# Attention with residual and norm, all in split fp32: first tensors, first M, row sums and the end rearranged

### What is the reference?

```python
def _layernorm(x, axis=-1, eps=1e-05):
    m = jnp.mean(x, axis=axis, keepdims=True)
    v = jnp.var(x, axis=axis, keepdims=True)
    return (x - m) / jnp.sqrt(v + eps)
# x (2048, 256); adj (2048, 2048); Wq, Wk, Wv (256, 2048); Wout (2048, 256)
n, d = x.shape; h = Wq.shape[1] // d; scale = d ** (-0.5)      # h = 8
q, k, v = ((x @ W).reshape(h, n, d) for W in (Wq, Wk, Wv))
a = jnp.einsum('hnd,hmd->hnm', q, k) * scale + adj + adj
mask = adj == 0.0
a = jax.nn.softmax(jnp.where(mask, -1000000.0, a), axis=-1)
a = jnp.where(mask, 0.0, a)
out = jnp.einsum('hnm,hmd->hnd', a, v).transpose(1, 0, 2).reshape(n, h * d)
return _layernorm(x + out @ Wout, axis=-1)
```

### Which lines change?

The first Wk, Wq and x tensors are laid out in DRAM as contiguous blocks in the order in which they are loaded. The first M is computed slice by slice with its three products in turn, the second block's M after it, and the later Ms one half at a time; the first q no longer waits for M's low part before its high products. Ahead of the first M there are 8 and 2 warm-up matmuls; there were 10 and 2. GpSimd joins the masks only after all four bias tiles are made. The row sums of the probabilities are two 512-column products with a matrix of ones, from which VectorE picks the diagonal with the identity and a reduction. At the end the y products are ordered by row tile, the steps of the two tiles are interleaved on VectorE, and one tile is normalised on GpSimd.

```diff
-    wq_t = dram("wq_t", [P, T, d])
-    wk_t = dram("wk_t", [CP, P, 2, T, d])
+    wq_t = dram("wq_t", [T, P, d])
+    wk_first = dram("wk_first", [T, P, d])
+    wk_second = dram("wk_second", [P, T, d])
+    wk_t = dram("wk_t", [CP - 1, P, 2, T, d])
     wv = dram("wv", [CP, P, T * 2 * d])
     wout = dram("wout", [H, P, T, d])
-    x_t = dram("x_t", [PAIRS, P, T * 2 * R])
+    x_first = dram("x_first", [T, P, 2 * R])
+    x_t = dram("x_t", [PAIRS - 1, P, T * 2 * R])
...
+    WARM_UPS = 8
...
+        def m_product(c, blocks, out, a, b, e, t, **kw):
+            return pe.matmul(out.rearrange("p (k e) -> p k e", k=2)[:, blocks],
+                             (wq_hi, wq_lo)[a][:, e, t * P:(t + 1) * P], (wk_hi, wk_lo)[b][c % 2][:, blocks, e, :], **kw)
+        def stage_first_m(k):
+            blocks = slice(k, k + 1)
+            for e in range(T):
+                landed = T + 1 if k else e + 1
+                for a, b in ((0, 0), (1, 0), (0, 1)):
+                    pe.wait_ge((wq_hi_ready, wq_lo_ready)[a], e + 1)
+                    pe.wait_ge((wk_hi_ready, wk_lo_ready)[b], landed)
+                    for t in range(T):
+                        done = m_product(0, blocks, first_m(k)[:, t, :], a, b, e, t,
+                                         start=a == b == e == 0, stop=b == 1 and e == T - 1)
+            done.then_inc(second_filled if k else filled, 1)
         def stage_m(c):
             f = fill("m", c)
-            claim(f, 1)
-            for blocks in (slice(0, 1), slice(1, 2)) if c == 0 else (slice(0, 2),):
-                def landed(e):
-                    return next(n + 1 for n, (pair, part, es) in enumerate(wk_pieces)
-                                if pair == c and part == blocks and es.start <= e < es.stop)
-                def m_of(t):
-                    bank = ps_o[:, t, :] if blocks == slice(1, 2) else half_of(f, t)
-                    return bank.rearrange("p (k e) -> p k e", k=2)[:, blocks]
-                def product(t, a, b, e, **kw):
-                    return pe.matmul(m_of(t), (wq_hi, wq_lo)[a][:, e, t * P:(t + 1) * P],
-                                     (wk_hi, wk_lo)[b][c % 2][:, blocks, e, :], **kw)
-                for e in range(T):
-                    pe.wait_ge(wq_hi_ready, e + 1)
-                    pe.wait_ge(wk_hi_ready, landed(e))
-                    for t in range(T):
-                        product(t, 0, 0, e, start=e == 0, stop=False)
-                for e in range(T):
-                    pe.wait_ge(wq_lo_ready, e + 1)
-                    for t in range(T):
-                        product(t, 1, 0, e, start=False, stop=False)
-                for e in range(T):
-                    pe.wait_ge(wk_lo_ready, landed(e))
-                    for t in range(T):
-                        done = product(t, 0, 1, e, start=False, stop=e == T - 1)
-                if blocks == slice(1, 2):
-                    done.then_inc(second_filled, 1)
-                else:
-                    done.then_inc(filled, 1)
+            claim(f, 0)
+            for at, t in enumerate(halves_of(f)):
+                if at:
+                    claim(f, 1)
+                for a, b in ((0, 0), (1, 0), (0, 1)):
+                    pe.wait_ge((wk_hi_ready, wk_lo_ready)[b], c + T + 1)
+                    for e in range(T):
+                        done = m_product(c, slice(0, 2), half_of(f, t), a, b, e, t,
+                                         start=a == b == e == 0, stop=b == 1 and e == T - 1)
+            done.then_inc(filled, 1)
...
+            pe.wait_ge(block_hi_ready, 1)
             for e in range(T):
                 pe.wait_ge(first_xt_hi, e + 1)
-                for t in halves_of(f):
-                    for a in range(2):
+                for a in range(2):
+                    if a > e:
+                        pe.wait_ge(evicted, fill("m", 0) + 1)
+                    for t in halves_of(f):
                         pe.matmul(half_of(f, t), (m_hi, m_lo)[a][:, 0, e, t * P:(t + 1) * P],
                                   xt_cut(0, 0)[:, e, :], start=a == e == 0, stop=False)
...
-            for h in range(2):
-                for s in range(ST):
-                    at = 2 * (ST * h + s)
-                    for den in (den_hi, den_lo):
-                        done = pe.matmul(ps_m[:, at:at + 2], den[:, h, s * P:(s + 1) * P], ones_r[:, :],
-                                         start=den is den_hi, stop=den is den_lo)
+            for den in (den_hi, den_lo):
+                done = pe.matmul(ps_m[:, :], ones_r[:, :], den[:, :, :].rearrange("p h r -> p (h r)"),
+                                 start=den is den_hi, stop=den is den_lo)
...
             pe.wait_ge(wo_lo_ready, H)
             pe.wait_ge(evicted, fill("z", ITEMS - 1, 1) + 1)
-            pe.wait_ge(o_hi_ready, LAST + 1)
-            for s in range(ST):
-                for h in range(2):
-                    for b in range(2):
-                        last_y_product(s, h, 0, 0, b, start=b == 0, stop=False)
             pe.wait_ge(o_lo_ready, LAST + 1)
-            for s in range(ST):
-                for h in range(2):
-                    last_y_product(s, h, 0, 1, 0, start=False, stop=False)
+            for h in range(2):
+                for a, b in ((0, 0), (0, 1), (1, 0)):
+                    last_y_product(0, h, 0, a, b, start=a == b == 0, stop=False)
+            for b in range(2):
+                last_y_product(1, 0, 0, 0, b, start=b == 0, stop=False)
             pe.wait_ge(o_hi_ready, LAST + 2)
             for h in range(2):
                 for b in range(2):
                     last_y_product(0, h, 1, 0, b, start=False, stop=False)
+            last_y_product(1, 0, 0, 1, 0, start=False, stop=False)
+            last_y_product(1, 1, 0, 0, 0, start=True, stop=False)
             pe.wait_ge(o_lo_ready, LAST + 2)
             for h in range(2):
                 last_y_product(0, h, 1, 1, 0, start=False, stop=True).then_inc(y_ps, 1)
-            for h in range(2):
-                for b in range(2):
-                    last_y_product(1, h, 1, 0, b, start=False, stop=False)
-                last_y_product(1, h, 1, 1, 0, start=False, stop=True).then_inc(y_ps, 1)
+            for a, b in ((0, 0), (0, 1), (1, 0)):
+                done = last_y_product(1, 0, 1, a, b, start=False, stop=a == 1)
+            done.then_inc(y_ps, 1)
+            for e, a, b in ((0, 0, 1), (0, 1, 0), (1, 0, 0), (1, 0, 1), (1, 1, 0)):
+                done = last_y_product(1, 1, e, a, b, start=False, stop=e == a == 1)
+            done.then_inc(y_ps, 1)
         warm_up()
-        stage_m(0)
+        stage_first_m(0)
+        stage_first_m(1)
...
+        pool.wait_ge(bias_ready, CP)
         for c in range(CP):
             join_masks(c)
...
+        pool.wait_ge(rstd_ready, 1)
+        pool.tensor_scalar(acc[:, 0, :], acc[:, 0, :], moments[:, 0, 0:1], rstd[:, 0:1],
+                           ALU.subtract, ALU.mult).then_inc(normed[0], 1)
...
-        def invert_sums(p):
+        def pick_sums(p):
             dve.wait_ge(denom_ps, p + 1)
             if p:
-                dve.wait_ge(weight_ready, p)
-            dve.reciprocal(rdenom[:, :, :].rearrange("p h s -> p (h s)"),
-                           ps_m[:, 0:4 * ST].rearrange("p (s o) -> p s o", o=2)[:, :, 0]).then_inc(rdenom_ready, 1)
+                dve.wait_ge(rdenom_ready, p)
+            dve.tensor_tensor(den_diag[:, :, :], ps_m[:, :].rearrange("p (s q) -> p s q", q=P),
+                              ident[:, :].unsqueeze(1).to_broadcast([P, 2 * ST, P]), ALU.mult).then_inc(diag_ready, 1)
+        def invert_sums(p):
+            dve.wait_ge(diag_ready, p + 1)
+            dve.tensor_reduce(denom[:, :], den_diag[:, :, :], AX.X, ALU.add).then_inc(denom_ready, 1)
+            dve.wait_ge(denom_ready, p + 1)
+            dve.reciprocal(rdenom[:, :, :].rearrange("p h s -> p (h s)"), denom[:, :]).then_inc(rdenom_ready, 1)
...
+        def take_stats(s):
+            dve.wait_ge(y_added, 2 * ST * LAST + 2 * s + 2)
+            dve.bn_stats(stats[:, s, :], acc[:, s, :]).then_inc(stats_ready, 1)
+        def take_moments(s):
+            dve.wait_ge(stats_ready, s + 1)
+            dve.bn_aggr(moments[:, s, :], stats[:, s, :]).then_inc(moments_ready, 1)
+        def invert_std(s):
+            dve.wait_ge(std_ready, s + 1)
+            dve.reciprocal(rstd[:, s:s + 1], std[:, s:s + 1]).then_inc(rstd_ready, 1)
         def normalise():
-            for s in range(ST):
-                for h in range(2):
-                    add_last(s, h)
-                dve.wait_ge(y_added, 2 * ST * LAST + 2 * (s + 1))
-                dve.bn_stats(stats[:, s, :], acc[:, s, :]).then_inc(stats_ready, 1)
-                dve.wait_ge(stats_ready, s + 1)
-                dve.bn_aggr(moments[:, s, :], stats[:, s, :]).then_inc(moments_ready, 1)
-            for s in range(ST):
-                dve.wait_ge(std_ready, s + 1)
```

(81 more changed lines are left out.)

### What does the profiler show before the change?

One profiled execution on the slowest core, in us unless ns is written; L12 is line 12 of the kernel. 1 busy time (PEld: TensorE's weight loads), 2 busy tenths in 40 slices (PEclk: granted clock), 3 DMA queues, 4 the chain that ended last, 5 costly groups with the idle time before them and its releaser, 6 DMA issues.

```text
span 397.0 us, 5795 instructions; the slowest of 8 cores (395.3 to 397.0 us)
## 1 busy us (share of the span) xinstructions
PE 387.2 (98%) x1784; PEld 320.9 (81%) x1784; DVE 261.6 (66%) x304; ACT 167.2 (42%) x201; POOL 188.8 (48%) x115
## 2 busy tenths in 40 slices
PE   7999999999999999999999999999999999999993
PEld 7777888888888888888888888888888888888883
DVE  2778977789657485664647296753737486889634
ACT  3642432364433427244251726416160714576521
POOL 0378842459544518355361807538080722258310
PEclk9999999999999999999999999999999999999997
DMA  6992000010000001201000001201000000100000
GB/s 183 319 317 83 2 0 2 0 53 2 1 2 0 0 2 54 81 1 28 0 0 2 0 0 57 75 6 26 2 0 0 2 1 2 26 2 26 0 2 26
DMA packets 5212, 13.73 MB, mean 35 GB/s; under 512 B 576, under 2 KB 1344, under 8 KB 5184
## 3 DMA queue, kind: packets, MB, share of 16 engines
q1 hardware_dynamic: 4896, 13.11, 10.4%
q10 hardware_dynamic: 288, 0.26, 0.3%
HBM read 13.11 MB, written 0.26 MB: 34 GB/s over the span
## 4 chain that ended last, share of the span: by engine, by line
PE 94%; DMA 2%; DVE 2%; issue 1%; SPq 0%; ACT 0%; DVEq 0%; ACTq 0%
PE ps_ring L426 22%; PE ps_o L455 22%; PE ps_ring L400 21%; PE ps_ring L378 14%; PE ps_ring L390 7%; PE ps_o L545 2%; PE ps_ring L330 2%; DMA staging<-x_t 2%; PE ps_misc L540 1%; PE ps_ring L545 1%; PE ps_ring L359 1%; PE ps_misc L518 0%; PE ps_misc L511 0%; DVE acc L1224 0%; DVE logits L1111 0%
## 5 line engine op out<-in xcount | busy, mean ns | idle before, releaser
L979 POOL TENSOR_TENSOR logits<-logits,maxes 128x1024 f32<-128x1024 f32 x23 | 54.9, 2402 | 86.5 <-DVE keymax L1125 55.4
L794 ACT ACTIVATE z_hi<-ps_ring 128x1024 fp32r<-128x1024 f32 (+1 forms) x35 | 29.1, 853 | 104.8 <-PE ps_ring L426 104.8
L1095 DVE TENSOR_TENSOR qk_lo<-ps_ring,qk_hi 128x1024 fp32r<-128x1024 f32 (+1 forms) x34 | 34.6, 1033 | 50.4 <-ACT qk_hi L751 50.4
L1162 DVE TENSOR_TENSOR z_lo<-ps_ring,z_hi 128x1024 fp32r<-128x1024 f32 (+1 forms) x35 | 34.7, 1007 | 23.5 <-ACT z_hi L794 23.5
L1111 DVE TENSOR_TENSOR logits<-ps_ring,bias 128x1024 f32<-128x1024 f32 (+1 forms) x39 | 39.5, 1027 | 12.6 <-PE ps_ring L400 11.6
L751 ACT ACTIVATE qk_hi<-ps_ring 128x1024 fp32r<-128x1024 f32 (+1 forms) x34 | 28.9, 870 | 37.4 <-PE ps_ring L390 37.4
L1154 DVE TENSOR_TENSOR p_lo<-logits,p_hi 128x1024 fp32r<-128x1024 f32 x32 | 41.1, 1308 | 3.4 <-ACT logits L784 3.3
L426 PE MATMUL ps_ring<-p_hi,xa_hi 128*128 128x512 f32 x128 | 39.9, 393 | 0.0
L426 PE MATMUL ps_ring<-p_hi,xa_lo 128*128 128x512 f32 x128 | 39.5, 390 | 0.0
L1125 DVE TENSOR_TENSOR keymax<-keymax,logits 128x512 f32<-128x512 f32 x48 | 35.3, 735 | 6.4 <-DVE logits L1111 3.8
L779 ACT ACTIVATE p_hi<-logits 128x1024 fp32r<-128x1024 f32 x32 | 33.8, 1056 | 11.3 <-DVE logits L1149 7.1
(11 more groups left out here) (177 smaller groups left out, 719.2 us busy)
## 6 DMA issues: line engine op xcount, KB each, us to landing
bias<-adj_t SPq DMA_DIRECT2D x4, 512.0 KB, 12.5
wo_raw<-wout SPq DMA_DIRECT2D x8, 256.0 KB, 3.0
logits<-wv SPq DMA_DIRECT2D x4, 512.0 KB, 11.5
staging<-x_n SPq DMA_DIRECT2D x4, 512.0 KB, 3.6
logits<-wk_t SPq DMA_DIRECT2D x3, 512.0 KB, 9.3
staging<-x_t SPq DMA_DIRECT2D x3, 512.0 KB, 3.5
staging<-x_t SPq DMA_DIRECT2D x2, 256.0 KB, 6.6
wo_raw<-wq_t ACTq DMA_DIRECT2D x2, 128.0 KB, 5.8
```

The costliest lines, as they stand in the source:

```text
L979: pool.tensor_tensor(tile, tile, maxes[h][:, :].unsqueeze(1).to_broadcast([P, WIDE // R, R]), ALU.subtract).then_inc(shifted, 1)
L1095: done = dve.tensor_tensor(lo, ps[:, banks, :].rearrange("p t (h r) -> p t h r", h=2), hi, ALU.subtract)
L1162: done = dve.tensor_tensor(lo, ps[:, banks, :].rearrange("p t (k r) -> p t k r", k=2), hi, ALU.subtract)
```

### How long did it take before?

| | |
|---|---|
| median of 3 runs | 399.57 us (399.45 to 400.42) |
| the profiled execution's own time | 398.65 us |
| its span, slowest core | 397.0 us (cores 395.3 to 397.0) |
| TensorE matmul (PE) | 387.2 us busy, 98% |
| VectorE (DVE) | 261.6 us, 66% |
| GpSimd (POOL) | 188.8 us, 48% |
| ScalarE (ACT) | 167.2 us, 42% |
| granted TensorE clock, all cores | 0.995 to 0.997 of full |
| chain that ended last | PE 94%, DMA 2%, DVE 2% |
| HBM traffic | 13.11 MB read, 0.26 MB written |

### Faster or slower?

New time over old: 0.9943, so faster.

| | before | changed |
|---|---|---|
| median | 400.5 us (14 runs) | 397.71 us (14 runs) |
| ratio, with 95% interval | 1 | 0.9943 [0.9926, 0.9961] |
| profiled execution's own time | 398.65 us | 399.42 us |
| span of the slowest core | 397.0 us | 397.8 us (core 2) |
| span of the median core | 396.5 us | 395.2 us |

What follows compares the result with a forecast made beforehand. TensorE, busy 387.2 of 397.0 us, was taken to set the time. Savings of 0.6 + 0.1 + 0.4 + 1.3 + 0.4 = 2.8 us (0.7%) gave a predicted 396.8 us, range 395.6 to 398.4.

Steps and rivals of the forecast that it cites:

- Sums: Row sums: eight two-column products took 0.78 us, two wide ones take 0.45; saves 0.33 us, four times: 1.3 us.
- VectorE's work for the sums: Row sums: VectorE gets a product and a reduction of 128x512, estimated 1.4 us per pair, where it mostly idles.
- Masks: Bias operation beside GpSimd: with mask joining held back, TensorE's 0.45 us wait on VectorE should go: 0.4 us.
- The start: First M and q: M finished earlier, first q products waiting only for its high part, 0.6 us; contiguous tensors 0.1 at most.
- The end: Final VectorE steps: interleaving two row tiles hides about four handovers of about 0.09 us: 0.4 us; GpSimd's tile saves little.

### Why was the prediction right, and which of its terms were not?

**The outcome.** The forecast was 396.8 us, 0.7% faster, and the measured ratio was 0.9943 [0.9926, 0.9961], 0.57% faster at 397.71 us. Two parts carry the gain. The first is the form of the row sums: two 512-column products with a matrix of ones in place of eight two-column ones. Each of the four sums puts the stream of TensorE 0.47 us further ahead, 1.9 us in all; this was read in the changed kernel and again in the kernel before with nothing but the wide sums, whose median core ended 1.3 us earlier. TensorE is busy for 97 to 98% of the span, so what its stream loses in length the whole kernel loses. The second is the new start: with the start of before put back into the changed kernel, the time rose from 395.62 to 397.64 us, of which 0.55 us are the median core's and the rest is that the slowest core stands further behind it.

**Sums: right mechanism, too small.** I took 0.33 us for each, from the 0.78 us of the eight products less twice 0.23. The eight starts occupy 0.81 us, and the first wide product behind them is also about 0.1 us late. Start to start, up to the next stage, it is 0.47 us.

**VectorE's work for the sums: a step that failed.** I held that the new product and reduction of 128x512 (0.68 us each) fall into idle time. For the first two pairs and the last they do. In the third pair the reduction and the reciprocal behind it stand ahead of the low part of o, which then begins 1.58 instead of 0.80 us after the row maxima, and TensorE is 0.53 us later by the last sums. The kernel with the wide sums alone lost the same 0.55 us there.

**Masks: right, too small.** I gave 0.4 us, the wait that the profile names. With the joining of masks put back to its early place (and the fourth bias tile back behind the running maximum) the bias operation took 2.31 us beside GpSimd instead of 1.21, TensorE waited 0.4 us for VectorE again, and the stretch from the first q to 62 us was 0.68 us longer.

**M by halves: missed.** The forecast had nothing for it. Computing the later Ms over both halves again cost 0.47 us in that stretch. In the trace before, the first four products of each later M take 1.0 us until the next four begin, where the others take 0.91, and the first of these Ms begins 0.25 us late.

**The start: about right in the median core, too small for the slowest.** I gave 0.7 us. In the first two profiles the first q of the median core came only 0.2 us earlier: the first M is done sooner, but TensorE then waits 0.5 to 2.0 us for the second Wk block on all eight cores, a wait that the old order of products hid. Profiles differ in this by more than 0.2 us, though. The median core's first q came at 10.94, 10.94 and 11.42 us in the three kernels with the old start and at 10.21 to 10.77 us in the five with the new one, so 0.2 to 0.7 us is what the record supports. What I left out is that the metric is the slowest core: over the runs on the chip of the experiments it ended 1.8 to 2.0 us behind the median core with the old start and 0.85 us behind it with the new one. Together that is the 2.0 us between 397.64 and 395.62 us; the two intervals overlap, so the size is rough. Which part of the start does it, the contiguous tensors, the order of the products or the fewer warm-ups, was not separated.

**The end: right on what it hides, wrong on the net.** I gave 0.4 us for interleaving the two row tiles and nothing for GpSimd. Interleaving shortened the steps from the first add to the last moments by 0.83 us (3.64 to 2.81). GpSimd then takes 1.23 us for its tile where VectorE takes 0.41, and since the stores leave in order, both go at 395.30 us, 0.80 us later after the moments than before. Net: 0.09 us between the changed kernel and the same kernel with the old end.

**The clock: not foreseen, and it took back 1.8 us.** In the first profile of the changed kernel the granted clock was 0.81 on all eight cores for 14 to 15 us from 16 to 21 us on, a rate between TensorE's two levels of 1.2 and 2.4 GHz, and pairs of products began 0.53 instead of 0.455 us apart. By the count of masked keys this had cost 1.68 us. In 13 of the 14 first runs every core had a mean clock of 0.985 to 0.993. The same kernel, unedited, on the chip of the experiments showed 1.00 throughout and a ratio of 0.9913 [0.9889, 0.9937], with a median core at 393.4 instead of 395.2 us. So the kernel's code is not a sufficient cause of the low clock, and its cause stays open; the parts that I suspected (M by halves, the start, the late masks) can't be convicted: none of them showed the dip there, whether undone or not. Whether it was the chip or the moment, no run tells, and whether the kernel before would dip where the changed one did is open; its one profile shows 0.995 to 0.997. The Trainium skill, page "TensorE: Matmul & The Clock Gate", Part 1 on the clock gate, describes a peak-current limit that takes a die to 13/16 of the clock (0.8125) and says that it holds while the load lasts. The level agrees with the 0.81 here; that it lasts does not, since the clock was 1.00 again on every core by 36 us with TensorE as busy as before.

**The sum.** Without the low clock, in the median core: start 0.2, masks 0.7, halves 0.5, other 0.2 that no run assigns, sums 1.9, VectorE -0.5, end 0.1, together the 3.1 us between 396.5 and 393.4 us. The slowest core adds 0.9 us, as it stands closer to the median: 4.0 us between 399.65 and 395.62 us. The low clock took 1.8 us of that in the first runs, where the median core gained 1.3 us and the kernel 2.3 us by the ratio (2.8 by the two medians). That the forecast of 2.8 us came close is in part luck: the sums and the masks were taken too small, the halves and the slowest core not at all, and a low clock that I had not foreseen took back about as much.

### What carries over to other kernels?

Where TensorE is the limit, count a small product by the distance between starts and not by its columns: eight two-column products cost as much as nearly four of 512 columns, even when the wide form multiplies the elementwise work behind it. Then look for the one place where that elementwise work stands ahead of something that TensorE waits for; it may be in one pair only. And give a slower engine a share of the end only if its result is ready by the time at which the fast engine's own store leaves. Where the metric is the slowest core, read the first product of the main stream on every core: here a spread of 2.9 us there was still a spread of 2.9 us at the end.

### What did the runs show of the hardware that was not expected?

- A granted clock of 0.81 of full, on both dies at once, for 14 to 15 us, with matmuls of 512 columns starting 0.262 instead of 0.227 us apart: seen in the first profile of the changed kernel, with mean clocks that fit it in 13 of its first 14 runs, and in no profile on the chip of the experiments.
- After TensorE had stood for 2.04 us some 8 us into the kernel, its clock averaged 0.66 from 10 to 15 us, which two levels of 1.2 and 2.4 GHz give; pairs of 256-column products then began 0.41 to 0.52 us apart instead of 0.235. That core ended 2.6 us after the median core. A shorter wait was followed by it on one core (two waits, 1.1 us in all: 0.72 from 10 to 15 us) and not on others (1.34 and 1.52 us: 1.00). The Trainium skill, page "TensorE: Matmul & The Clock Gate", Part 1, says that an idle TensorE falls back to 1.2 GHz; the row of 0.66 agrees with that level, and the waits of 1.34 and 1.52 us show that not every idle stretch does it.
- A VectorE operation of 128x1024 fp32 with both tensors in SBUF took 2.31 us beside GpSimd's operations on two tensors and 1.21 us without them. Beside the operation on one tensor with which GpSimd makes the masks, the same VectorE operation took 1.21 to 1.22 us in all kernels looked at (core 4 before: at 25.54 and 28.37 us, with GpSimd busy from 16.90 to 29.38). Those with a PSUM operand took 1.21 to 1.23 us either way.
